# A graph layer on one core: edge windows of 40 nodes, later places for half of the edge sums, and a shorter inverse root

### What does this kernel compute?

```python
xn = layernorm(x)
# graph part: sum over edges, then an LSTM cell from a zero state
agg = segment_sum(xn[src], dst, 6250)
h = relu(agg @ W_rel + b_rel + xn @ W_root)              # 512 wide
i, f, g, o = split(h @ W_ih.T + b_ih + b_hh, 4)
gnn = (sigmoid(o) * tanh(sigmoid(i) * tanh(g))) @ W_fc + b_fc
# mixer: linear attention (8 heads) and a feed-forward of 1024, each with a layernorm
mix = mixer(xn)
x = x + gnn + mix
# two of eight experts, chosen for all nodes together, then a layernorm
z = layernorm(x)
out = x + layernorm(z + sum(w[e] * (gelu(z @ W1[e] + b1[e]) @ W2[e] + b2[e]) for e in top2))
```

### What does the change do?

W, the number of nodes that a supergroup's window and one-hot matrices span, goes from 64 to 40. In the LSTM stage the edge sums 5 to 8 stand behind gate products 6, 7, 8 and 9 in place of 5, 6, 7 and 8; the places of sums 1 to 4 stay. A Newton round takes three operations in place of four: the factor -0.5 goes into the square, and the addition of 1.5 into the last product.

```diff
-W = 64
+W = 40
...
     for _ in range(rounds):
-        step(nc.vector.tensor_tensor(t, y, y, ALU.mult))
+        step(nc.vector.scalar_tensor_tensor(out=t, in0=y, scalar=-0.5, in1=y, op0=ALU.mult, op1=ALU.mult))
         step(nc.vector.tensor_tensor(t, t, v, ALU.mult))
-        step(nc.vector.tensor_scalar(t, t, -0.5, 1.5, ALU.mult, ALU.add))
-        step(nc.vector.tensor_tensor(y, y, t, ALU.mult))
+        step(nc.vector.scalar_tensor_tensor(out=y, in0=t, scalar=1.5, in1=y, op0=ALU.add, op1=ALU.mult))
...
-RSQRT_STEPS = 14
+RSQRT_STEPS = 11
...
-    EDGE_PLACES = ((0, 0), (0, 1), (0, 2), (1, 0), (1, 1), (1, 2), (2, 0), (2, 1))
+    EDGE_PLACES = ((0, 0), (0, 1), (0, 2), (1, 0), (1, 2), (2, 0), (2, 1), (2, 2))
```

### Where does the old version spend its time?

One profiled execution on the slowest core, in us unless ns is written; L12 is line 12 of the kernel. 1 busy time (PEld: TensorE's weight loads), 2 busy tenths in 40 slices (PEclk: granted clock), 3 DMA queues, 4 the chain that ended last, 5 costly groups with the idle time before them and its releaser, 6 DMA issues. The chain is left out here.

```text
span 1951.4 us, 32138 instructions
## 1 busy us (share of the span) xinstructions
PE 1690.7 (87%) x9842; PEld 1275.8 (65%) x9842; DVE 1131.0 (58%) x2926; ACT 622.1 (32%) x1131; POOL 1042.9 (53%) x1062
## 2 busy tenths in 40 slices
PE   5883799999999998299999999999999992999995
PEld 4762466666566666177777777777777772888885
DVE  7864567766667676324434344343433434699998
ACT  3540233333333332122222232322222232454452
POOL 3235777766666677175456444664446301555553
PEclk9995899999999999699999999999999996999998
DMA  6644334443333333443334323343234202011111
GB/s 206 222 170 128 111 116 119 124 121 113 112 112 110 112 109 111 149 124 99 95 91 128 104 78 90 112 119 93 87 88 126 80 21 81 22 42 42 42 49 46
DMA packets 113531, 200.12 MB, mean 103 GB/s; under 512 B 15593, under 2 KB 81999, under 8 KB 113231
## 3 DMA queue, kind: packets, MB, share of 16 engines
q0 software_dynamic: 39936, 109.11, 19.4%
q1 hardware_dynamic: 73551, 90.47, 14.3%
HBM read 160.62 MB, written 38.89 MB: 102 GB/s over the span
## 5 line engine op out<-in xcount | busy, mean ns | idle before, releaser
L1292 POOL DMA_INDIRECT g_ring<-table_dram,g_stage x384 | 384.3, 1001 | 335.2 <-PE psG L1521 215.2
L666 POOL DMA_INDIRECT ring<-table_dram,stage x448 | 437.1, 976 | 180.7 <-issue 124.2
L1561 PE MATMUL psF<-h_split,w_ih 128*128 128x500 f32 (+1 forms) x1872 | 455.4, 398 | 2.1 <-DVE h_split L1404 2.1
L1561 PEld LDWEIGHTS psF<-h_split,w_ih 128*128 128x128 f32 x1872 | 347.9, 196 | 66.7 <-DVE h_split L1404 2.5
L1784 POOL TENSOR_TENSOR hg_split<-hg,hg_split 128x500 fp32r<-128x500 f32 (+1 forms) x104 | 139.2, 1349 | 128.4 <-ACT hg_split L1812 117.9
L1019 PE MATMUL psF<-x1T,w 128*128 128x500 f32 (+1 forms) x416 | 191.7, 596 | 14.7 <-ACT x1T L733 14.7
L1031 PE MATMUL psN<-w,ffh 128*125 128x256 f32 x800 | 183.5, 385 | 15.6 <-DVE ya L841 15.6
L1031 PEld LDWEIGHTS psN<-w,ffh 128*125 128x125 f32 x800 | 148.4, 189 | 40.7 <-issue 19.7
L1897 PE MATMUL psF<-z_split,e 128*128 128x500 f32 (+1 forms) x624 | 148.6, 384 | 17.9 <-DVE z_split L1827 17.9
L1908 PE MATMUL psN<-e,hg_split 128*125 128x512 f32 x400 | 145.3, 400 | 4.8 <-POOL hg_split L1784 3.3
L1387 DVE TENSOR_TENSOR accT<-accT,psG 128x128 f32 x96 | 27.6, 288 | 205.8 <-PE psG L1521 190.1
(11 more groups left out here) (191 smaller groups left out, 2700.1 us busy)
## 6 DMA issues: line engine op xcount, KB each, us to landing
ring<-table_dram,stage POOLq DMA_INDIRECT x448
xin<-in_x SPq DMA_DIRECT2D x7, 896.0 KB, 6.0
xn_dram<-xnb SPq DMA_DIRECT2D x7, 896.0 KB, 7.7
table_dram<-xhl SPq DMA_DIRECT2D x7, 896.0 KB, 9.2
xT_dram<-xnT SPq DMA_DIRECT2D x7, 896.0 KB, 11.0
g_ring<-table_dram,g_stage POOLq DMA_INDIRECT x384
xng<-xn_dram SPq DMA_DIRECT2D x12, 500.0 KB
s_dram<-yb SPq DMA_DIRECT2D x12, 500.0 KB
```

Of the source, the lines that this page charges most:

```text
L666: pool.indirect_dma_start(out=ring[:, r, c, :], out_offset=None, in_=io["table_dram"][:, :], in_offset=bass.IndirectOffsetOnAxis(ap=stage[ ...
L1292: pool.indirect_dma_start(out=ring[:, r, c, :], out_offset=None, in_=io["table_dram"][:, :], in_offset=bass.IndirectOffsetOnAxis(ap=stage[ ...
L1561: last = nc.tensor.matmul(psF[:, pos % F, 0:n], w_ih[:, wp, k, x * DH + m * P:x * DH + (m + 1) * P], h_s[:, xp, k, 0:n], start=(k == 0 and ...
```

### How fast was the old version?

| | before |
|---|---|
| median time | 1954.14 us |
| the profiled execution's own time | 1953.3 us |
| its span in the profile | 1951.4 us |
| TensorE (PE) busy | 1690.7 us, 87% |
| VectorE (DVE) busy | 1131.0 us, 58% |
| GpSimd (POOL) busy | 1042.9 us, 53% |
| ScalarE (ACT) busy | 622.1 us, 32% |
| chain that ended last, by engine | DVE 11%; issue 3%; PE 1% |
| edge sums in the mixer, first and last start | 172.6 and 789.5 us |
| edge sums in the LSTM stage, first and last start | 845.6 and 1553.2 us |

### What happened to the run time?

The edit saved 3.9% of the run time.

The changed kernel took 1876.93 us, the median of four runs (1874.88 to 1881.77), beside 1954.09 us for the kernel before: a ratio of 0.9613, 95% interval 0.9591 to 0.9634. Its profiled execution took 1881.77 us, with a span of 1880.0 us, 71.4 us less than before; it was the slowest of the four, so the traces show a few us less of the gain than the medians.

A forecast was written before the change was run, and what follows sets the result against it. The prediction took TensorE to set the pace where the change acts, busy 186 of 200 us in the mixer stretch. Its savings, 34 + 3 + 10 + 5 = 52 us, gave 1902 us, range 1885 to 1919.

The forecast's parts named there:

- the filled wait: LSTM stage: a gate product of 2.81 us fills edge sum 8's 3.42 us wait, saving 34 us over twelve groups.
- gather 8 lands when it did: LSTM stage: sums 1 to 4 keep their places, so GpSimd refills the ring at the same moments; no size given.
- part of the wait stays: LSTM stage: a 2.81 us product fills a 3.42 us wait; shorter sums mostly lengthen what is left.
- a gather that lands ahead of the later place: LSTM stage: gather 8 would land before sum 8's later place, giving 1885 us in total.
- VectorE's later split of the inputs: LSTM stage: VectorE splits inputs later relative to TensorE, but three gate products, 8.4 us, still cover that.
- 18 to 22 ns a matmul with 40 columns: Edge sums on TensorE: estimated down from 29 ns with 64 columns, about 0.15 us a sum.
- the mixer's 10 us: Mixer: shorter sums give 1.2 us a group, partly stopped by GpSimd's issues, leaving 10 us over the stage.
- a mixer held wholly by GpSimd: Mixer: GpSimd's issues and pauses would hold the stage wholly, giving about 1915 us in total.
- the 3 us forecast: LSTM stage: shorter edge sums mostly lengthen what is left of the wait, so 3 us over twelve groups.
- The shorter roots: VectorE: three rounds lose 3 operations of about 0.2 us; about 5 us from front, mixer turnarounds and final chain.
- The repair pass: Runs if a supergroup's 512 edges span over 40 nodes, costing about 17,000 us; called improbable, slower 0.03.

### Why was the prediction wrong in size?

**The main cause.** In the LSTM stage each group of 500 nodes has eight edge sums between its twelve gate products, and the eighth sum waited for its gathered rows. Moving sums 5 to 8 one gate product later carries the outcome: with this alone the kernel took 1901.78 us in place of 1955.22 us, 53.4 us of the 77. In eleven of the twelve groups it saves 4.4 us. 2.8 us of that is the gate product (2.81 us) that now runs while TensorE waited for the eighth gather: the wait fell from 3.31 to 0.51 us. 1.6 us is the clock: behind ten of the eleven long waits the granted clock was down to half for a while, and the products there ran slowly.

**The step that failed.** The prediction priced the filled wait at 2.8 us a group, 34 us over twelve, and took the products behind it as costing the same before and after. It left out what the wait did to the clock. The traces: the eighth sum and the four products behind it took 13.07 us a group before. With extra matmuls in the gap, and the gather landing as late as ever, they took 11.47 us, and the kernel 16.7 us less. 1.60 us times eleven groups is 17.6 us of the 25 us by which the forecast missed. In the profiled executions the LSTM groups gave 54.9 us where 37 us had been forecast, and everything else 16.5 us where 15 us had been. The row was there to be read: the granted clock of the LSTM groups was 0.97 before and is 1.00 after. In one group before, the clock read 1.00 in the gap, 0.59 and 0.50 in the stretches behind it, then 0.94 and 1.00. 0.50 of 2.4 GHz is the lower of the clock's two levels, 1.2 GHz. The Trainium skill, page "TensorE: Matmul & The Clock Gate", section "Part 1: The HAM clock gate", says that TensorE's clock is passed through at half its rate when the engine was idle and in full when it was busy; this trace agrees in ten of eleven groups, with 0.50 behind 3.21 us of standing still, and with 1.00 in all eleven where extra matmuls filled that gap.

**A smaller slip in the same term.** The wait was taken to stand in each of the twelve groups. The first group waited only 0.76 us, so the filled wait alone is 31 us over eleven groups and not 34 us.

**What held.** The prediction said that gather 8 lands when it did, since the first four sums keep their places: with the places alone, the time from the first to the eighth sum was 27.36 us, against 27.42 us before. It said that part of the wait stays: 7.4 us of 38.3 us stay, so the case of a gather that lands ahead of the later place did not come. The 1885 us that it gave for that case do not come out of its rows: the whole wait is 38.3 us, only 4 us more than the 34 us already counted. It said that VectorE's later split of the inputs is covered by the three products left: TensorE's waits in the LSTM groups hold none for that split.

**The narrower windows.** The prediction estimated 18 to 22 ns a matmul with 40 columns, 0.15 us less a sum. The sum went from 0.47 to 0.42 us in the LSTM stage, 26 ns a matmul, and to 0.41 us in the mixer: little over a third of the estimate. That the mixer's 10 us came true (10.9 us with the windows alone and with everything) is luck. The prediction had cut about 17 us of shorter sums down to 10 us, because GpSimd's issues would stop part of it. GpSimd was put at about 42 us of a 44 us group; the rows that it cites give 40.1 us with the pauses in which GpSimd waited for nothing, and 44.1 us with all pauses. With the windows alone TensorE's idle time in the mixer hardly rose, from 64.6 to 66.0 us, so little was stopped (and a mixer held wholly by GpSimd would have been 1912 us by the forecast's own terms, not about 1915), and its work fell from 552.3 to 540.0 us. The shorter sums are 6.8 us of this. About 5 us more, by estimate, come from the clock, as 34.4 us of the work ran at half of it in place of 44.5 us. Why the clock was lowered less there was not tried.

In the LSTM stage the windows alone gave 9.4 us, more than the 3 us forecast: GpSimd's 16 issues up to the eighth gather took 20.31 us in place of 20.83 us, so the gather landed sooner, and fewer waits were followed by a lowered clock (nine of eleven in place of ten). On top of the moved places it is 0.5 us a group, 6 us. Why the issues are shorter was not tried; VectorE works less in that time, but no run takes the two apart.

**The shorter roots.** They were priced at 5 us, as VectorE mostly runs behind TensorE. Alone they gave 12.4 us, interval 9.6 to 16.2 us. So this term was too small for a kernel with wide windows; the profiled execution has 7.1 us of it ahead of the LSTM groups' first output product, 1.6 us in those groups and 2.3 us behind them. The three parts alone add up to 53.4 + 22.9 + 12.4 = 88.7 us, against 77 us together. The mixer shows the overlap: windows alone bring its edge sums to 606.0 us, roots alone to 613.4 us from 616.9 us, both together again to 606.0 us.

**The other side.** The repair pass, which would have cost milliseconds if a set of 512 edges spanned more than 40 nodes, did not run: the program has the same 9842 matmuls as before. Its price of about 17,000 us is 15,300 us by its own factors (208 by 157 by 0.47 us).

### What carries over to other kernels?

When an engine waits regularly for a transfer, price the wait and also the granted clock right behind it: here a 3.3 us wait cost on average 1.6 us more in the products after it. Moving the consumer of a late transfer behind work that is due anyway removed most of the wait and all of the lowered clock; where no such work exists, matmuls that nobody reads keep the clock up, here for 16.7 us. Changes that shorten the work of engines feeding the same bound do not add up: measure them alone and together.

### What did the runs show of the hardware that had not been expected?

A sum of 16 matmuls of 128x128 f16 weights took 0.47 us with 64 columns and 0.42 us with 40: 37.5% fewer columns gave 11% less time, 29 and 26 ns a matmul. At 40 columns the pace no longer follows the columns: in step with them it would be 18 ns.

The granted clock stayed at 1.00 behind the waits of the kernel after, the longest of which was 1.7 us, and was lowered behind ten of the eleven long waits of the kernel before, which were 3.07 to 3.50 us. The exception was the longest of them: behind 3.50 us the clock read 1.00. With the windows of 40 nodes alone the clock was lowered behind a wait of 2.76 us and not behind two of 2.99 and 3.10 us. So of two waits of nearly the same length one can be followed by a lowered clock and one not.
